# Second attention's value sweep: the one-hots move from VectorE (one wide comparison a half) to GpSimd (eight comparisons a half)

## The chip, the cores and the metric

One core of a Trainium2 chip runs the whole program. The metric is the device time of one execution in microseconds (us), the median of several runs. The engines are named as the profile names them: PE is TensorE (PEld its weight loads), DVE is VectorE, ACT is ScalarE, POOL is GpSimd, SP is SyncE, which here issues transfers.

## What is computed

A stack of four graph layers on 3125 nodes of 128 features and 50000 edges, each with a layer norm and a ReLU ahead of it and a residual sum behind it. The change lies in the last step of the third layer, its second attention (2 heads of 128 features, the mean of the heads):

```
alpha = einsum('ehc,ehc->eh', q[dst], k[src]) / sqrt(C)
p = exp(alpha - amax[dst])
denom = segment_sum(p, dst) + 1e-16
out = segment_sum(p[:, :, None] * v[src], dst) / denom[:, :, None]
out = out.mean(axis=1)          # over the 2 heads
return out + x @ Ws + bs
```

The sweep in question computes the weighted segment sum: for each edge, weight of head 0 times its value row plus weight of head 1 times its value row, added up over the edges that end at one node. By then `alpha` holds the finished weights, with the division and the 1/2 of the mean in them.

## The kernel before

Edges are sorted by the node that they end at and padded into 416 tiles of 128 edges, one edge to a partition. Each tile falls into one block of 128 nodes. A segment sum over a tile is a matmul on PE: a one-hot matrix (128 edges by 128 nodes of the block, a 1 where the edge ends at the node) is the weight operand, the weighted value rows are the moving one, and the product is added into the block's place in PSUM.

Tiles are taken eight at a time (`HU = 8`); eight tiles are called a half, four halves make a pass of the loop, and 13 passes make 52 halves. `m = half_no(i, h)` counts them. All engines run their own loop over the same 52 halves (`each_half`) and meet by semaphores, whose names stand in `ph("...")`. The order of instructions on each engine is the order in which the code is written; nothing reorders them.

In a half of this sweep (the names begin with `L2F`):

- SP loads the value rows of eight tiles, both heads side by side, into a quarter of `ring256` (four quarters, so loads run up to four halves ahead). The left 128 columns of a tile are head 0, the right 128 head 1.
- DVE's `mix` copies the half's weights into `relw` (two slots, used in turn), which lets ACT begin; multiplies head 1 of all eight tiles by its weights in one instruction of 128x1024 elements (line 1814); makes the eight one-hots in one comparison of 128x1024 elements (`one_hots`, line 1157, called at 1816) into one of the two slots of `ohv`, which has to wait until PE has used that slot two halves earlier (`L2F_product`); then waits for ACT and adds head 0 to head 1 (line 1819).
- ACT's `scale_l2f` multiplies head 0, tile by tile, by its weight (line 2091, eight instructions, the weight a per-partition scalar from `relw`).
- PE's `sums_f` waits for the one-hots and for the sum, and does eight matmuls (line 2579), each two instructions in the trace.

POOL has no part in this sweep. Its queue holds, one behind the other, two multiplications of the softmax ahead of the sweep (`weights_of`, line 926) and then the gathers of the fourth layer, which begin with a small copy of indices (line 862) and then wait for that layer's table. `gate` is POOL's way to wait: a wait and an increment of a semaphore that nobody reads.

When the 52 halves are done, PE closes the sums and DVE adds them to the node features (line 1823); from there the fourth layer's norms follow.

Of the kernel before, what the change touches and what calls it, by code (L numbers as in the profile page):

```python
# [25 lines left out]
def gnn_stack(nc, a, out):  # L26
    f32, bf16, i32 = mybir.dt.float32, mybir.dt.bfloat16, mybir.dt.int32
    ALU, ACT, AX = mybir.AluOpType, mybir.ActivationFunctionType, mybir.AxisListType.X
# [10 lines left out]
    HU = 8  # L39
# [34 lines left out]
    with ctx:  # L74
        def sb(name, shape, dt=f32):
            return ctx.enter_context(nc.sbuf_tensor(name, shape, dt))

        def sem(name):
            return ctx.enter_context(nc.semaphore(name))
# [27 lines left out]
        rec = [sb("rec_s", [P, T, RW[0]]), sb("rec_d", [P, T, RW[1]])]  # L107
# [3 lines left out]
        iota_f = sb("iota_f", [P, P])  # L111
# [21 lines left out]
        def carve(at, shape, dt=f32):  # L133
            return view(work, at, shape, dt)
# [29 lines left out]
        ohv = carve(8192, [2 * HU, P])  # L164
# [7 lines left out]
        relw = sb("relw", [P, 2, HU, 5])  # L172
# [223 lines left out]
        def ph(name):  # L396
            if name not in made:
                made[name] = sem(name)
            return made[name]
# [46 lines left out]
        def half_no(i, h):  # L446
            return i * S4 + h
# [18 lines left out]
        def copied(i, h):  # L466
            return targets_loaded(G - 1, h) + (i + 1) * 16
# [7 lines left out]
        def values_copied(i, h):  # L475
            return reloaded(G - 1, h) + -(-(XH - h) // S4) * HU * 16 + (i + 1) * 16
# [4 lines left out]
        def kv_slots(h):  # L481
            return ring512[h // 2][:, (h % 2) * HU:(h % 2 + 1) * HU, :]
# [10 lines left out]
        def tiles_of(i, h):  # L493
            return ds(i * U + h * HU, HU)

        def each_half(eng, half):

            with eng.Fori(0, G) as i:
                for h in range(S4):
                    half(i, h)  # L500
# [268 lines left out]
        def _(pool):  # L769
# [17 lines left out]
            def gate(s, n):  # L787
                pool.wait_ge(s, n)
                pool.sem_inc(s_gate, 1)
# [62 lines left out]
            def gathers(name, o, table, width, landing, *ready):  # L852

                r = rounds[name]
                if name in RING and RING[name] == 0:
                    pool.sem_inc(ph("ring_free"), S4)

                def slots(i, h, again):
                    if again:
                        pool.wait_ge(s_gath[h], (r * G + i) * HU * 16)  # L860
                        pool.sem_inc(s_gate, 1)
                    nc.gpsimd.tensor_copy(idx_slot[:, h * HU:(h + 1) * HU],  # L862
                                          rec[o][:, tiles_of(i, h), 0].bitcast(i32)).then_inc(ph("indices"), 1)

                def fetch(h, ks):
                    for k in ks:
                        to = kv_slots(h)[:, k, :] if name == "L2D" else landing[:, h * HU + k, 0:width]
                        nc.gpsimd.indirect_dma_start(  # L868
                            to, None, table,
                            bass.IndirectOffsetOnAxis(ap=idx_slot[:, h * HU + k:h * HU + k + 1], axis=0)).then_inc(s_gath[h], 16)  # L870

                def half(i, h, nxt, again):
                    gate(ph("indices"), r * G * S4 + half_no(i, h) + 1)
                    if name in RING:
                        gate(ph("ring_free"), RING[name] + half_no(i, h) + 1)
                        if name == "L2A" and not (isinstance(i, int) and i == 0):
                            gate(s_rows[h], copied(i - 1, h))
                        if name == "L2D" and not (isinstance(i, int) and i == 0):
                            gate(s_rows[h], values_copied(i - 1, h))
                        if name == "L2D" and isinstance(i, int) and i == 0 and h >= 2:  # L880
                            gate(ph("n2b_evac"), NB + 2 + (h - 1) * HU)
                    elif not (isinstance(i, int) and i == 0):
                        gate(sig(name, "_product"), nth(name, i, h) + 1)
                    fetch(h, range(0, QU))
                    if nxt:
                        slots(*nxt, again)
                    fetch(h, range(QU, HU))

                slots(0, 0, r > 0)
                for stored, n in ready:  # L890
                    gate(stored, n)
                for h in range(S4):
                    half(0, h, (0, h + 1) if h < S4 - 1 else (1, 0), r > 0 or h == S4 - 1)
                with pool.Fori(1, G - 1) as i:
                    for h in range(S4):
                        half(i, h, (i, h + 1) if h < S4 - 1 else (i + 1, 0), True)
                for h in range(S4):
                    half(G - 1, h, (G - 1, h + 1) if h < S4 - 1 else None, True)
# [25 lines left out]
            def weights_of(n, h):  # L924
                gate(ph("sm_steps"), sm_step(n, "inverse", h))
                nc.gpsimd.tensor_tensor(pw[0:TQ, h, :], pw[0:TQ, h, :], tot[0:TQ, h, :], ALU.mult).then_inc(ph("sm_weights"), 1)
# [46 lines left out]
            gathers("L2D", 1, t_kv, 512, None, (ph("node_rows"), ROWS["n2b"] + 16 * CH))  # L973
            for h in range(2):
                weights_of(2, h)
            gathers("L3", 1, t_h3, F, ring, (ph("node_rows"), ROWS["n3"] + 16 * CH))

        @block.vector
        def _(dve):
            V = nc.vector  # L980
# [175 lines left out]
            def one_hots(out_t, o, i, h, iota=iota_f[:, :]):  # L1156
                return V.tensor_tensor(out_t, rec[o][:, tiles_of(i, h), 1:2].to_broadcast([P, HU, P]),  # L1157
                                       iota.unsqueeze(1).to_broadcast([P, HU, P]), ALU.is_equal)
# [72 lines left out]
            with dve.Fori(0, CH) as i:  # L1231
                s = Steps(dve, ph("node_dve"), i, NLN, DONE["n0"])
# [574 lines left out]
            def mix(i, h):  # L1807

                s = h % 2
                m = half_no(i, h)  # L1810
                v = ring256[:, h * HU:(h + 1) * HU, F:2 * F]
                V.tensor_copy(relw[:, s, :, 1:3], alpha[:, tiles_of(i, h), 0:2]).then_inc(ph("L2F_weights"), 1)
                dve.wait_ge(s_rows[h], values_reloaded(i, h))
                V.tensor_tensor(v, v, alpha[:, tiles_of(i, h), 1:2].to_broadcast([P, HU, F]), ALU.mult).then_inc(ph("L2F_mixed"), 1)
                dve.wait_ge(ph("L2F_product"), m + 1)
                one_hots(ohv[:, s * HU:(s + 1) * HU, :], 1, i, h).then_inc(ph("L2F_onehot"), 1)
                dve.wait_ge(ph("L2F_mixed"), 2 * m + 1)
                dve.wait_ge(ph("L2F_scaled"), m * HU + HU)
                V.tensor_tensor(v, v, ring256[:, h * HU:(h + 1) * HU, 0:F], ALU.add).then_inc(ph("L2F_mixed"), 1)
# [42 lines left out]
        def _(act):  # L1862
# [220 lines left out]
            def scale_l2f(i, h):  # L2083

                s = h % 2
                m = half_no(i, h)
                act.wait_ge(ph("L2F_weights"), m + 1)
                act.wait_ge(s_rows[h], values_reloaded(i, h))
                for k in range(HU):
                    v = ring256[:, h * HU + k, 0:F]  # L2090
                    A.activation(v, v, ACT.Copy, scale=relw[:, s, k, 1:2]).then_inc(ph("L2F_scaled"), 1)  # L2091
# [17 lines left out]
        def _(pe):  # L2109
# [122 lines left out]
            with pe.Fori(0, CH) as i:  # L2232
                pe.wait_ge(ph("node_dve"), DONE["n0"] + i * NLN + NLN)
                for b in range(CB):
                    last = M.transpose(psf[:, b * P:(b + 1) * P], hs[:, b, :], ident[:, :])
# [3 lines left out]
                for b in range(CB):  # L2239
                    last = M.matmul(psf[:, 1024 + b * P:1024 + (b + 1) * P], hT[:, b * P:(b + 1) * P], w01[:, :],  # L2240
                                    start=True, stop=True)
# [60 lines left out]
            for n, bank in enumerate(BANKS):  # L2302
                pe.wait_ge(ph("node_normed"), NORMED["n1"] + bank[-1] + 1)
                for b in bank:
                    last = M.transpose(psum_blocks[:, b, :], h_all[:, b, :], ident[:, :])
# [226 lines left out]
            for n in range(NB):  # L2532
                if n >= 2:
                    pe.wait_ge(ph("n2b_evac"), NB + 2 + max(n - 3, -1))
                last = by_heads(n, ps[:, 4 + n % 4, 0:256], lambda h: wq2[h // 2][:, h % 2, :])
                if n < OVERWRITTEN:
                    last = by_heads(n, ps[:, 4 + n % 4, 256:384], lambda h: ws2[:, h, :])
# [35 lines left out]
            def sums_f(i, h):  # L2573
                m = half_no(i, h)
                blocks = blocks_of(1, i, h)
                pe.wait_ge(ph("L2F_onehot"), m + 1)
                pe.wait_ge(ph("L2F_mixed"), 2 * m + 2)
                for k in range(HU):
                    last = M.matmul(psum_blocks[:, ds(blocks[k], 1), :], ohv[:, (h % 2) * HU + k, :],  # L2579
                                    ring256[:, h * HU + k, F:2 * F].unsqueeze(1), start=False, stop=False)  # L2580
                last.then_inc(ph("L2F_product"), 1)
                pe.wait_ge(ph("L2F_product"), m + 3)
                pe.sem_inc(ph("ring_free"), 1)
# [58 lines left out]
```

## Time and profile before

| | us |
|---|---|
| median of 3 runs (lowest, highest) | 5036.46 (5032.81, 5039.90) |
| the profiled execution, its own time | 5036.57 |
| span of that profile | 5034.6 |
| the sweep: from DVE's first copy of weights to its addition into the node features | 4226.6 to 4437.3 |
| busy over the whole span: PE, DVE, ACT, POOL | 3064.4, 2714.5, 1002.3, 3231.0 |

All times of the trace count from the start of the span. The span is 1.97 us shorter than the execution's own time, and the execution lies 0.11 us above the median. In the rows, a DVE instruction that is issued right behind another starts up to 0.08 us before the one ahead is shown to end; from start to start is what a step costs on its engine.

### The profile page before, as it was taken

The page shows a single profiled execution, that of the slowest core. Times are in us where ns is not written, and L with a number is a line of the kernel's source. Part 1 is how long each engine was busy: PE and PEld are TensorE (multiplying, and loading weights), DVE is VectorE, ACT ScalarE, POOL GpSimd, SP SyncE. Part 2 cuts the span into 40 slices and gives each one's busy share as a digit, 9 for nine tenths or more (in the row PEclk, how much of TensorE's full clock was granted, in tenths as well). Part 3 has the DMA queues.
Part 4 walks back from the last instruction along what each step waited for, and adds up shares of the span by engine and source line. Part 5 has one row for each costly group of instructions (what it writes and reads, how often), then busy time and mean ns, then how long its engine had stood idle before and what let it go on. Part 6 is the DMA issues. An engine that isn't in the chain of part 4 may idle for free.

```text
span 5034.6 us, 72023 instructions
## 1 busy us (share of the span) xinstructions
PE 3064.4 (61%) x16862; PEld 2237.5 (44%) x16868; DVE 2714.5 (54%) x6744; ACT 1002.3 (20%) x3383; POOL 3231.0 (64%) x3618
## 2 busy tenths in 40 slices
PE   6665577884667551444458888588966654533333
PEld 5454466663445451344433333475644333533333
DVE  8667533333454486333349988773166667951111
ACT  2333300000000172000015555472000002630000
POOL 2777777776777773777747777451167771037775
PEclk8555567665787585655569889699987776866565
DMA  2212211113111262333333444352289996721112
GB/s 66 70 30 54 59 52 52 52 52 41 26 26 26 15 109 37 79 80 80 79 61 124 131 128 126 83 162 67 86 283 335 334 334 193 270 73 52 52 52 53
DMA packets 293246, 514.03 MB, mean 102 GB/s; under 512 B 83818, under 2 KB 168672, under 8 KB 286408
## 3 DMA queue, kind: packets, MB, share of 16 engines
q0 software_dynamic: 118112, 235.59, 18.3%
q1 hardware_dynamic: 175056, 277.55, 18.0%
q8 instruction: 31, 0.51, 0.0%
q14 instruction: 47, 0.39, 0.0%
HBM read 410.51 MB, written 102.38 MB: 102 GB/s over the span
## 4 chain that ended last, share of the span: by engine, by line
POOL 36%; issue 25%; PE 16%; DVE 14%; ACT 4%; DMA 3%; DVEq 1%; POOLq 1%; SPq 1%; ACTq 0%; PEldq 0%
POOL work L868 31%; PE ps L2508 3%; POOL acc L868 2%; DVE acc L1700 2%; ACT work L1885 2%; PE ps L2202 1%; PE ps L2146 1%; PE ps L2142 1%; ACT work L2091 1%; PE ps L2292 1%; PE ps L2548 1%; POOL idx_slot L862 1%; DMA work<-t_v,idx_slot 1%; PE ps L2579 1%; DVE work L1382 1%
## 5 line engine op out<-in xcount | busy, mean ns | idle before, releaser
L868 POOL DMA_INDIRECT work<-t_h,idx_slot x832 | 798.9, 960 | 547.8 <-DMA t_h<-acc 305.4
L868 POOL DMA_INDIRECT work<-t_v,idx_slot x832 | 796.9, 958 | 266.7 <-issue 221.9
L2202 PE MATMUL ps<-work 128*128 128x128 f32 (+1 forms) x2496 | 629.8, 409 | 533.9 <-DMA work<-t_h,idx_slot 325.9
L2202 PEld LDWEIGHTS ps<-work 128*128 128x128 f32 x2496 | 522.8, 297 | 579.3 <-issue 579.3
L868 POOL DMA_INDIRECT work<-t_xl,idx_slot x416 | 418.2, 1005 | 124.3 <-issue 110.7
L2476 PE MATMUL ps<-big,work 128*128 x832 | 419.9, 660 | 95.5 <-DVE work L1368 53.0
L806 POOL DMA_INDIRECT rec_by_src<-sc_rec_s,sc_idx x392 | 394.3, 1006 | 113.3 <-issue 103.0
L2548 PE MATMUL ps<-big,work 128*128 x832 | 312.1, 527 | 202.1 <-DVE aS L1762 155.2
L1177 DVE TENSOR_SCALAR big<-iota_f,big 128x128 f32<-128x128 f32 x264 | 83.3, 316 | 536.1 <-PE ps L2221 534.9
L868 POOL DMA_INDIRECT work<-t_kv,idx_slot x208 | 202.8, 975 | 251.9 <-DMA t_kv<-big 173.6
L2548 PEld LDWEIGHTS ps<-big,work 128*128 128x128 f32 x832 | 197.1, 257 | 316.7 <-issue 287.4
L2428 PE MATMUL ps<-work 128*128 128x128 f32 x832 | 195.5, 429 | 211.6 <-DVE work L1577 211.6
L2476 PEld LDWEIGHTS ps<-big,work 128*128 128x128 f32 x832 | 168.0, 210 | 309.3 <-issue 309.2
L1628 DVE TENSOR_TENSOR acc<-ps,work 128x512 f32<-128x512 f32 x416 | 279.2, 682 | 47.9 <-DMA work<-t_h,idx_slot 33.7
L2033 ACT ACTIVATE acc<-acc 128x128 f32<-128x128 f32 x832 | 250.0, 301 | 245.5 <-DVE acc L1628 245.5
L2221 PE MATMUL ps<-big 128*128 128x416 f32 x528 | 290.4, 704 | 0.0
L1157 DVE TENSOR_TENSOR work<-rec_d,ps 128x1024 f32<-128x1024 f32 x52 | 63.2, 1221 | 410.6 <-PE ps L2202 410.1
L2428 PEld LDWEIGHTS ps<-work 128*128 128x128 f32 x832 | 180.9, 330 | 216.2 <-issue 216.2
L2201 PEld LDWEIGHTS ps<-one_column,work 128*128 128x128 f32 x832 | 194.2, 287 | 156.0 <-issue 156.0
L868 POOL DMA_INDIRECT acc<-t_kv,idx_slot x208 | 205.0, 986 | 65.9 <-issue 55.2
L2201 PE MATMUL ps<-one_column,work 128*128 128x1 f32 x832 | 165.2, 268 | 114.6 <-DMA work<-t_v,idx_slot 113.8
L1198 DVE TENSOR_SCALAR work<-iota_f,relw 128x128 f32<-128x128 f32 x832 | 225.6, 366 | 3.8
(519 smaller groups left out, 6498.2 us busy)
## 6 DMA issues: line engine op xcount, KB each, us to landing
work<-rows_of_v_by_position SPq DMA_DIRECT2D x52, 1024.0 KB
work<-relT_by_dst SPq DMA_DIRECT2D x156, 256.0 KB, 3.4
rows_of_h_by_position<-work SPq DMA_DIRECT2D x52, 512.0 KB
work<-rows_of_h_by_position SPq DMA_DIRECT2D x52, 512.0 KB
rows_of_v_by_position<-work SPq DMA_DIRECT2D x26, 1024.0 KB
rows_of_v_by_position<-acc SPq DMA_DIRECT2D x26, 1024.0 KB
work<-t_v,idx_slot POOLq DMA_INDIRECT x832
work<-dloT_by_src SPq DMA_DIRECT2D x52, 256.0 KB
```

The lines of the kernel that those rows point to most:

```text
L806: nc.gpsimd.indirect_dma_start(rec_dram[o], bass.IndirectOffsetOnAxis(ap=sc_idx[:, h * HU + k:h * HU + k + 1], axis=0), sc_rec[o][:, h * H ...
L868: nc.gpsimd.indirect_dma_start(to, None, table, bass.IndirectOffsetOnAxis(ap=idx_slot[:, h * HU + k:h * HU + k + 1], axis=0)).then_inc(s_g ...
L1198: last = V.tensor_scalar(oh[:, h * HU + k, :], iota_f[:, :], pair[:, k, 0:1], pair[:, k, 1:2], ALU.is_equal, ALU.mult)
L1628: V.tensor_tensor(prod[:, k, :].rearrange("p (h c) -> p h c", h=4), q, g, ALU.mult).then_inc(sig("L2A", "_multiplied"), 1)
L2033: ins = A.activation(q, q, ACT.Copy, accum_out=aS[:, s * HU + k, hd:hd + 1])
L2201: M.matmul(weights_sum[:, ds(b, 1)], oh[:, s, :], one_column[:, :], start=False, stop=False)
L2202: ins = M.matmul(psum_blocks[:, ds(b, 1), 0:width], oh[:, s, :], ring[:, h * HU + k, 0:width].unsqueeze(1), start=False, stop=False)
L2221: M.matmul(records_sum, row_oh[:, k, :], column_oh[:, k, :], start=False, stop=False).then_inc(ph("records_added"), 1)
L2428: last = M.matmul(psum_blocks[:, ds(blocks[k], 1), :], oh[:, (h % 2) * HU + k, :], ring140[:, h * HU + k, 0:F].unsqueeze(1), start=False, ...
L2476: M.matmul(q_bank(h, k).unsqueeze(1), ohT[:, s, k * P:(k + 1) * P], big[:, ds(blocks[k], 1), :], start=True, stop=True).then_inc(sig("L2A" ...
L2508: last = M.matmul(to, acc[:, n, h * P:(h + 1) * P], weights(h), start=h == 0, stop=h == 3)
L2548: last = M.matmul(ps[:, k % 4, 0:256].unsqueeze(1), ohT[:, s, k * P:(k + 1) * P], q2[:, ds(blocks[k], 1), :], start=True, stop=True)
```

## The change

POOL makes the one-hots: for each half eight comparisons of one tile (128x128), each against one column of `relw`, which gets the edges' node numbers as a fourth used column. DVE loses its wide comparison and its wait for PE, and gets a second small copy (the node numbers, 128x8) ahead of the copy of the weights; that copy waits until POOL has finished the half two before, whose slot of `relw` it overwrites. The waits of POOL, ACT and PE follow the new counts.

```diff
@@ POOL, behind weights_of(2, h)
+            def one_hots_l2f(i, h):
+                gate(ph("L2F_product"), half_no(i, h) + 1)
+                gate(ph("L2F_weights"), 2 * half_no(i, h) + 2)
+                for k in range(HU):
+                    last = nc.gpsimd.tensor_scalar(ohv[:, h % 2 * HU + k, :], iota_f[:, :], relw[:, h % 2, k, 3:4], None, ALU.is_equal)
+                last.then_inc(ph("L2F_onehot"), 1)
+
+            pool.sem_inc(ph("L2F_onehot"), 2)
+            each_half(pool, one_hots_l2f)
             gathers("L3", 1, t_h3, F, ring, (ph("node_rows"), ROWS["n3"] + 16 * CH))
@@ DVE, mix
+                dve.wait_ge(ph("L2F_onehot"), m + 1)
+                V.tensor_copy(relw[:, s, :, 3:4], rec[1][:, tiles_of(i, h), 1:2]).then_inc(ph("L2F_weights"), 1)
                 V.tensor_copy(relw[:, s, :, 1:3], alpha[:, tiles_of(i, h), 0:2]).then_inc(ph("L2F_weights"), 1)
                 dve.wait_ge(s_rows[h], values_reloaded(i, h))
                 V.tensor_tensor(v, v, alpha[:, tiles_of(i, h), 1:2].to_broadcast([P, HU, F]), ALU.mult).then_inc(ph("L2F_mixed"), 1)
-                dve.wait_ge(ph("L2F_product"), m + 1)
-                one_hots(ohv[:, s * HU:(s + 1) * HU, :], 1, i, h).then_inc(ph("L2F_onehot"), 1)
                 dve.wait_ge(ph("L2F_mixed"), 2 * m + 1)
@@ ACT, scale_l2f
-                act.wait_ge(ph("L2F_weights"), m + 1)
+                act.wait_ge(ph("L2F_weights"), 2 * m + 2)
@@ PE, sums_f
-                pe.wait_ge(ph("L2F_onehot"), m + 1)
+                pe.wait_ge(ph("L2F_onehot"), m + 3)
```

DVE's queue at the first half of the sweep, before (line 1812 is the copy of weights, 1814 head 1's product, 1157 the one-hots, 1819 the sum; `work` is the memory from which `ring256` and `ohv` are carved, `rec_d` holds the edges' node numbers):

```order
L1812 COPY relw<-alpha 128x8x2
L1813 ISA
L1814 ISA [waits rows_moved0]
L1814 TENSOR_TENSOR work<-work,alpha 128x8x128
L1815 ISA
L1157 ISA [waits L2F_product]
L1157 TENSOR_TENSOR work<-rec_d,iota_f 128x1024
L1817 ISA
L1818 ISA [waits L2F_mixed]
L1819 TENSOR_TENSOR work<-work 128x8x128 [waits L2F_scaled]
```

The same place after; lines have moved by ten and one more:

```order
L1823 ISA [waits L2F_onehot]
L1823 COPY relw<-rec_d 128x8
L1824 ISA
L1824 COPY relw<-alpha 128x8x2
L1825 ISA
L1826 ISA [waits rows_moved0]
L1826 TENSOR_TENSOR work<-work,alpha 128x8x128
L1827 ISA
L1828 ISA [waits L2F_mixed]
L1829 TENSOR_TENSOR work<-work 128x8x128 [waits L2F_scaled]
```

The comparison and its wait for PE are gone from between the product and the sum; a copy with a wait for POOL's one-hots stands at the head.

POOL's queue between the softmax's last multiplications and the fourth layer's gathers, before:

```order
L868 DMA acc<-t_kv,idx_slot 128x512 x7
L926 TENSOR_TENSOR acc<-acc 104x512 [waits sm_steps] x2
L862 COPY idx_slot<-rec_d 128x8 [waits gathered0]
L868 DMA work<-t_h,idx_slot 128x128 [waits node_rows,indices]
L868 DMA work<-t_h,idx_slot 128x128 x3
```

And after, with the first of the four halves in the loop's body:

```order
L926 TENSOR_TENSOR acc<-acc 104x512 [waits sm_steps] x2
L498 UNCONDITIONAL_BRANCH
L498 ISA
L788 ISA [waits L2F_product]
L981 TENSOR_SCALAR work<-iota_f,relw 128x128 [waits L2F_weights]
L981 TENSOR_SCALAR work<-iota_f,relw 128x128 x7
L788 REGISTER_ALU
```

The loop with its eight comparisons a half now stands ahead of the index copy of line 862 and of every gather of the fourth layer.

## Rows read from the trace of the kernel before

**Rows 1.** Timeline of one half: start us, duration us, engine, line, operation, count, [idle before].

```profile
4320.71 0.17 DVE L1812 COPY relw<-alpha 128x16 f32 x1
4320.79 1.22 DVE L1814 TENSOR_TENSOR work<-work,alpha 128x1024 f32<-128x1024 f32 x1
...
4321.01 2.44 ACT L2091 ACTIVATE work<-work,relw 128x128 f32<-128x128 f32 x8 [1.47 <-DVE relw L1812]
4321.93 1.22 DVE L1157 TENSOR_TENSOR work<-rec_d,iota_f 128x1024 f32<-128x1024 f32 x1
...
4323.49 1.23 DVE L1819 TENSOR_TENSOR work<-work 128x1024 f32<-128x1024 f32 x1 [0.34 <-ACT work L2091]
4324.63 0.17 DVE L1812 COPY relw<-alpha 128x16 f32 x1
```

**Rows 2.** Groups, 4220 to 4440: shapes, count | busy us, mean ns | idle before, releasers.

```profile
L2091 ACT ACTIVATE work<-work,relw 128x128 f32<-128x128 f32 x416 | 127.2, 388 | 76.1 <-DVE relw L1812 76.1
L2579 PE MATMUL ps<-work 128*128 128x128 f32 x832 | 126.9, 315 | 80.4 <-DVE work L1814 26.1 <-issue 22.9 <-DVE work L1157 19.9
...
L1819 DVE TENSOR_TENSOR work<-work 128x1024 f32<-128x1024 f32 x52 | 63.7, 1224 | 12.8 <-ACT work L2091 12.8
L1157 DVE TENSOR_TENSOR work<-rec_d,iota_f 128x1024 f32<-128x1024 f32 x52 | 63.4, 1219 | 6.5 <-PE ps L2579 6.4
```

**Rows 3.** The sweep's stretch: busy us (instructions) of PE, PEld, DVE, ACT, POOL; clock.

```profile
4226.50:4437.30 210.80, 129.76 (x845) 116.74 (x844) 186.23 (x208) 128.47 (x417) 0.00 (x0) 0.85 0.70 239
```

**Rows 4.** Waits, 4220 to 4440: who waited for whom, us in total, times, longest.

```profile
ACT work L2091 <- DVE relw L1812: 76.1, 52, 2.6
...
DVE work L1819 <- ACT work L2091: 12.8, 44, 0.3
...
DVE work L1157 <- PE ps L2579: 6.4, 8, 1.6
```

**Rows 5.** Timeline of the sweep's end.

```profile
4434.48 2.05 PE L2579 MATMUL ps<-work 128*128 128x128 f32 x16 [1.41 <-issue]
...
4437.31 3.49 DVE L1823 TENSOR_TENSOR x_nodes<-x_nodes,ps 128x3200 f32<-128x3200 f32 x1 [5.15 <-PE ps L2184]
```

**Rows 6.** POOL's one tensor-scalar comparison elsewhere, by line: ns min/median/max, first and last start.

```profile
L921 POOL TENSOR_SCALAR big<-big,tile_cols x8: 470/474/1221, 3178.1 to 3182.6; 104x80 f32<-104x80 f32 x8
```

**Rows 7.** Timeline of these eight: all together, first, fifth; DVE beside the fifth.

```profile
3178.09 5.01 POOL L921 TENSOR_SCALAR big<-big,tile_cols 104x80 f32<-104x80 f32 x8 [3.89 <-ACT tile_cols L1974]
...
3178.09 1.05 POOL L921 TENSOR_SCALAR big<-big,tile_cols 104x80 f32<-104x80 f32 x1 [3.89 <-ACT tile_cols L1974]
...
3180.52 1.22 POOL L921 TENSOR_SCALAR big<-big,tile_cols 104x80 f32<-104x80 f32 x1
...
3180.15 1.31 DVE L1469 TENSOR_TENSOR_SCAN acc<-acc 104x512 f32<-104x512 f32 x1
```

**Rows 8.** Timeline: POOL's index copy beside two DVE instructions, elsewhere.

```profile
2049.49 1.22 DVE L1577 TENSOR_TENSOR work<-work,zE 128x1024 f32<-128x1024 f32 x1
2050.05 0.70 POOL L862 COPY idx_slot<-rec_d 128x8 int32<-128x8 int32 x1
...
2772.11 0.68 DVE L1628 TENSOR_TENSOR acc<-ps,work 128x512 f32<-128x512 f32 x1
...
2772.42 0.20 POOL L862 COPY idx_slot<-rec_d 128x8 int32 x1
```

**Rows 9.** Groups on POOL, whole span, for the price of a width of 128.

```profile
L930 POOL MEMSET acc<- 128x512 f32 x2 | 1.0, 524 | 0.0
...
L781 POOL TENSOR_SCALAR_AFFINE_SELECT ident<-ident 128x128 f32<-128x128 f32 x1 | 0.3, 292 | 0.2 <-POOL big L779 0.2
...
L770 POOL MEMSET ident<- 128x128 f32 x1 | 0.2, 204 | 0.3 <-POOLq L2632 0.3
```

**Rows 10.** Timeline: a small DVE tensor-scalar beside a row of POOL instructions.

```profile
3232.59 2.26 DVE L1414 TENSOR_SCALAR work<-work 128x80 f32<-128x80 f32 x1
...
3234.27 1.04 POOL L940 MEMSET acc<- 128x512 f32 x2
```

## The prediction

> **What bounds the kernel now.** I read the sweep's stretch first, then one half in order of time, then the waits. Over the stretch DVE is busy 186.2 of 210.8 us, ACT 128.5, PE 129.8 and POOL not at all [rows 3]. That looks like a sweep bound by DVE with an idle engine beside it; the order of time says something else. In one half [rows 1] the copy of weights starts at 4320.71, ACT's eight products start at 4321.01 (0.30 later) and last 2.44, DVE's sum starts right behind them at 4323.49 and the next copy at 4324.63 (1.14 later). 0.30 + 2.44 + 0.04 + 1.14 = 3.92, which is the whole half (4320.71 to 4324.63). The chain runs from copy to ACT to sum to the next copy. In the 2.48 us in which ACT works, DVE has head 1's product (1.14 from start to start) and the one-hots (1.22), and is done 0.34 before ACT. So the comparison of line 1157, 63.4 us over the sweep [rows 2], lies beside ACT. The waits say the same: DVE's sum waited for ACT in 44 of 52 halves, 12.8 us in all, and only in 8 halves was the comparison itself late, because PE still held its slot (6.4 us in all) [rows 4]. Taking it off DVE can give back those 6.4 us and no more.
>
> **What the change removes.** 52 comparisons of 1.22 us that end before ACT does: nothing on the chain. With them go the 6.4 us of waits for PE. DVE would then be free 1.2 + 0.3 us in each half, waiting for ACT: that is what is late next.
>
> **What it adds on DVE.** One copy of 128x8 a half ahead of the copy that ACT waits for. The nearest row is the existing copy, 0.08 from start to start [rows 1]. The 52 halves now average (210.8 - 3.5 - 6.4) / 52 = 3.86 us, without the 6.4 of waits for PE and the 3.5 that lie around them (worked out below); with the second copy the chain would be 3.94. The new wait at its head is for POOL's half two before; behind it on DVE stand both copies, the product and the sum, and ACT and PE wait for those.
>
> **What it adds on POOL.** Eight comparisons a half, in a row. The trace has this operation once, eight times 104x80 with a per-partition scalar [rows 6]. Six of the eight took about 0.47; all eight took 5.01, two of them 1.05 and 1.22, so the other six cost (5.01 - 1.05 - 1.22) / 6 = 0.457 from start to start [rows 7]. The new ones are 128 wide. From below, the 48 more columns cost nothing: 0.457. By POOL's memset they cost 48 x (524 - 204) / 384 ns = 0.04 [rows 9], which gives 0.497; if everything scaled with the width, 0.457 x 128 / 80 = 0.73. I take 0.52, close to the memset's slope, since most of 0.457 for 80 columns must be a fixed price. Eight make 4.16 us, already more than the chain's 3.94.
>
> The Trainium skill (GPSIMD Engine Reference, section 4.1) says that a one-input operation on GpSimd runs roughly at line rate. By that and its 1.2 GHz the 128 columns would stream in an estimated 0.11 us, eight in 0.85 us, and POOL would be hidden; the eight rows at 0.47 us for 80 columns do not bear it out for this operation, and the sum does not use it. It is the fourth rival's ground.
>
> **What the two cost each other.** The fifth comparison began 0.37 after a DVE scan that reads two operands from the same memory, and took 1.22 in place of 0.47: 0.75 of blocking; the scan took 1.31 [rows 7]. The index copy of POOL took 0.70 when it began 0.56 into a DVE product of two such operands, and 0.20 beside a DVE instruction whose first operand is PSUM (`ps`) [rows 8]. So POOL stands still while DVE reads two operands outside PSUM. Both passes that DVE keeps in a half, the product and the sum, are of that kind (work<-work,alpha and work<-work, [rows 1]), 128x1024 like the one of line 1577. Each can hold POOL for at most its own 1.14; the measured case cost 0.75, since POOL's instruction ahead of it was still under way when the scan began. I take 0.85, near the measured one but above it, because a pass starts at any point of POOL's instruction. Two make 1.70.
>
> **The sum.** POOL's half is 4.16 + 1.70 = 5.86 us, against 3.94 for the chain DVE-ACT-DVE: POOL becomes the bound, the other engines run up to two halves ahead and then wait for it. Around the 52 halves lie 0.4 at the head (two copies, then POOL's start), 0.3 from POOL's last one-hot to PE's start, 2.05 for PE's eight tiles and 0.78 from there to the addition (4434.48 + 2.05 to 4437.31) [rows 5], 3.5 in all. 52 x 5.86 + 3.5 = 308.2 against 210.8 now [rows 3]: 97.4 us more. All of it is on the path, because the next layer's norms begin with the addition of line 1823. The profiled execution took 5036.6 us of its own (the median of the runs is 5036.5), so the forecast is 5134 us.
>
> Edits at no cost: ACT's and PE's waits are the same waits with other numbers. PE's products took 126.9 us for 52 halves [rows 2], 2.4 each, at a mean granted clock of 0.85 [rows 3]; with the clock at its lower level (1.2 of 2.4 GHz) throughout they could take at most twice the 2.05 of a quick half [rows 5], 4.1, still under 5.86. So PE has left its slot of one-hots when POOL wants it. POOL's index copy for the fourth layer moves behind the sweep; its cover is the norms behind line 1823, and it would cost its 0.2 us if they were gone. SP's loads follow PE's release, four quarters deep.
>
> **Rivals.** *The copies starve.* A small tensor-scalar on DVE (128x80) took 2.26 us while POOL ran one instruction behind the other, and came through only during the memsets that began at 3234.27 [rows 10]. If DVE's two small copies are held in the same way until POOL's run of eight ends, the weights of the next half come late and POOL waits for them: two copies and the hand-over, 0.45 us, on top of each half. 52 x 6.31 + 3.5 = 331.6, 5157 us. The Trainium skill (SBUF — State Buffer, section "Who interferes with whom") counts `copy` among the operations that can take the port pair shared with GpSimd, and lets the later comer wait for the whole instruction; by it a copy would wait for one comparison, a few tenths, which DVE's lead hides. *The comparison scales with its width*: 8 x 0.73 + 1.70 = 7.54, 5221 us. *No blocking*, because these operands do not collide as the scan's did: 8 x 0.52 = 4.16, 52 x 4.16 + 3.5 = 219.8, 5046 us. *Not slower at all*: POOL's half stays under 3.94 us, which decides it; a one-input POOL instruction of 128x128 took 0.292 [rows 9], and 8 x 0.292 + 2 x 0.75 = 3.84. Then the chain keeps its pace, the 6.4 us of waits go and 52 x 0.08 come: 52 x 3.94 + 3.5 = 208.4, 5034 us, no change that can be measured. Against it stand the eight rows at 0.47 for a narrower tile.
>
> **How the numbers follow.** The forecast (POOL bound and blocked) gets 0.70, starving copies 0.12, cost by width 0.06, no blocking 0.05, not slower 0.05, something else 0.02. The forecast's own bounds: below, 8 x 0.457 + 2 x 0.75 = 5.16, 5098 us; above, 8 x 0.52 + 2 x 1.14 = 6.44, 5164 us, or with 0.61, the middle between the memset's slope and the full width, 8 x 0.61 + 1.70 = 6.58, 5171 us. The range is 5090 to 5185, a little beyond either for parts of both together; it holds the forecast and the starving copies, 0.82, and leaves out the rest. A measurement of this kernel can tell about 0.2% (10 us) from no change. "Not slower" and half of "no blocking" fall within it; nothing but a mishap in favour gives more than 10 us, since only 6.4 us of waits are there to win.
>
> **What would show it.** POOL busy almost through the whole sweep, in a stretch of about 308 us; the comparisons of line 981 with a lowest duration near 0.5 and a quarter of them well over 1 us; DVE's waits mostly for POOL (the copy of line 1823), nearly 2 us a half, and ACT idle for more than half of the time; DVE's product and sum stretched by 0.1 or so at most. The forecast is wrong if line 981's shortest is near 0.3 or above 0.7, if long ones are missing (no blocking), or if ACT's idle time is still ended by the chain DVE-ACT with a half of 3.94. Starving copies would show as copies of several us on DVE and POOL idle at each half's start.

## The result, and the profile after

The changed kernel takes 5167.8 us (median; 5165.5 to 5172.8) against 5037.4 for the kernel before: ratio 1.0262, 95% interval 1.0247 to 1.0277, some 130 us slower. The forecast was 5134, in a range of 5090 to 5185. In the profiled execution (span 5163.8) the sweep runs from 4218.6 to 4566.5, 347.9 us against 210.7; behind it both kernels take 597.3. The sweep alone accounts for the loss (in this execution it began 8 us earlier; over all profiles here it begins between 4219 and 4240, with POOL's loop and without it, so nothing is read into that). So below the length of the sweep is compared, from the first copy of weights to the addition into the node features, each from one profile, and the ratio of the times beside it.

The stretch, with the columns of [rows 3]:

```profile
4218.60:4566.50 347.90, 188.50 (x845) 172.60 (x844) 143.73 (x209) 128.47 (x417) 342.22 (x417) 0.60 0.42 145
```

POOL, idle before, is busy 342.2 of 347.9 us, DVE 143.7 in place of 186.2. The mean granted clock of PE falls from 0.85 to 0.60, in a sweep in which PE waits 158.9 us for POOL; at that pace its products still end in time (185.7 us for 52 halves, 3.6 each, against a half of 6.62).

The groups that answer to [rows 2]:

```profile
L981 POOL TENSOR_SCALAR work<-iota_f,relw 128x128 f32<-128x128 f32 x416 | 342.1, 841 | 2.9 <-DVE relw L1824 2.9
L2589 PE MATMUL ps<-work 128*128 128x128 f32 x832 | 185.7, 414 | 158.9 <-POOL work L981 158.9
...
L2101 ACT ACTIVATE work<-work,relw 128x128 f32<-128x128 f32 x416 | 127.2, 388 | 207.8 <-DVE relw L1824 207.8
L1826 DVE TENSOR_TENSOR work<-work,alpha 128x1024 f32<-128x1024 f32 x52 | 63.7, 1226 | 0.1
L1829 DVE TENSOR_TENSOR work<-work 128x1024 f32<-128x1024 f32 x52 | 63.7, 1226 | 75.0 <-ACT work L2101 75.0
```

A mean of 841 ns hides two kinds of comparison. One line's minimum, median and maximum, the view of [rows 6], shows them:

```profile
L981 POOL TENSOR_SCALAR work<-iota_f,relw x416: 590/596/1680, 4219.0 to 4560.5; 128x128 f32<-128x128 f32 x139
```

312 of the 416 take 0.60 (0.577 from start to start), 104 take 1.38 to 1.68 and none lies between: as many long ones as DVE has passes (a product and a sum in each of 52 halves). Which two of eight, the order of time of one half shows (columns of [rows 1]):

```profile
4385.21 0.60 POOL L981 TENSOR_SCALAR work<-iota_f,relw 128x128 f32<-128x128 f32 x1
4385.41 0.19 DVE L1823 COPY relw<-rec_d 128x8 f32 x1 [2.38 <-POOL work L981]
...
4385.54 0.30 DVE L1824 COPY relw<-alpha 128x16 f32 x1
...
4385.76 1.23 DVE L1826 TENSOR_TENSOR work<-work,alpha 128x1024 f32<-128x1024 f32 x1
...
4385.79 1.67 POOL L981 TENSOR_SCALAR work<-iota_f,relw 128x128 f32<-128x128 f32 x1
...
4387.43 1.17 POOL L981 TENSOR_SCALAR work<-iota_f,relw 128x128 f32<-128x128 f32 x2
...
4388.43 1.23 DVE L1829 TENSOR_TENSOR work<-work 128x1024 f32<-128x1024 f32 x1 [1.44 <-ACT work L2101]
...
4388.59 1.53 POOL L981 TENSOR_SCALAR work<-iota_f,relw 128x128 f32<-128x128 f32 x1
...
4392.03 0.19 DVE L1823 COPY relw<-rec_d 128x8 f32 x1 [2.37 <-POOL work L981]
```

The comparison that begins 0.03 after DVE's product takes 1.67, the one that begins 0.16 after DVE's sum 1.53; the two between them 0.60 each. DVE's passes themselves are not stretched (1.23, as before). All 104 long ones end 0.47 to 0.49 after the pass that they met, so what one pays depends on where in the pass it begins. At the head of the half DVE has waited 2.4 us for POOL's half two before; so DVE's order hangs on POOL's, and the two meet at nearly the same points in each half: 0.01 to 0.27 into the product, 0.15 to 0.32 into the sum. The waits sum it up, as in [rows 4]:

```profile
ACT work L2101 <- DVE relw L1824: 207.8, 52, 4.2
...
PE ps L2589 <- POOL work L981: 158.9, 52, 6.3
DVE relw L1823 <- POOL work L981: 117.0, 50, 2.4
DVE work L1829 <- ACT work L2101: 75.0, 52, 1.5
```

DVE, ACT and PE all end up waiting for POOL. From half to half it is 6.62 us.

### The profile page after: what moved, and what is told of

Read it like the earlier page. It is cut to its first block, busy times and chain, and to the rows that moved or that the text cites. A ratio compares the mean times of both kernels' runs of the same rounds, so it can differ in the third digit from the quotient of the medians.

```text
span 5163.8 us, 72649 instructions
## 1 busy us (share of the span) xinstructions
PE 3109.4 (60%) x16862; PEld 2286.1 (44%) x16868; DVE 2673.8 (52%) x6744; ACT 1002.4 (19%) x3383; POOL 3563.2 (69%) x4034
## 4 chain that ended last, share of the span: by engine, by line
POOL 43%; issue 25%; PE 13%; DVE 12%; DMA 2%; ACT 2%; DVEq 1%; POOLq 1%; SPq 1%; ACTq 0%; PEldq 0%
POOL work L868 32%; POOL work L981 6%; PE ps L2518 3%; POOL acc L868 3%; DVE acc L1710 2%; ACT work L1895 1%; PE ps L2156 1%; PE ps L2152 1%; POOL idx_slot L862 1%; PE ps L2302 1%; POOL rec_by_src L806 1%; DVE alpha L1396 1%; DVE work L1392 1%; PE ps L2212 1%; DMA work<-t_v,idx_slot 1%
## 5 line engine op out<-in xcount | busy, mean ns | idle before, releaser
L2486 PE MATMUL ps<-big,work 128*128 x832 | 402.5, 635 | 114.3 <-DVE work L1378 74.1
L2558 PE MATMUL ps<-big,work 128*128 x832 | 311.8, 530 | 199.6 <-DVE aS L1772 144.8
L981 POOL TENSOR_SCALAR work<-iota_f,relw 128x128 f32<-128x128 f32 x416 | 342.1, 841 | 2.9 <-DVE relw L1824 2.9
L2438 PE MATMUL ps<-work 128*128 128x128 f32 x832 | 193.0, 426 | 206.9 <-DVE work L1587 206.9
L2589 PE MATMUL ps<-work 128*128 128x128 f32 x832 | 185.7, 414 | 158.9 <-POOL work L981 158.9
```

The costliest lines, as they stand in the source:

```text
L981: last = nc.gpsimd.tensor_scalar(ohv[:, h % 2 * HU + k, :], iota_f[:, :], relw[:, h % 2, k, 3:4], None, ALU.is_equal)
L2438: last = M.matmul(psum_blocks[:, ds(blocks[k], 1), :], oh[:, (h % 2) * HU + k, :], ring140[:, h * HU + k, 0:F].unsqueeze(1), start=False, ...
L2486: M.matmul(q_bank(h, k).unsqueeze(1), ohT[:, s, k * P:(k + 1) * P], big[:, ds(blocks[k], 1), :], start=True, stop=True).then_inc(sig("L2A" ...
L2558: last = M.matmul(ps[:, k % 4, 0:256].unsqueeze(1), ohT[:, s, k * P:(k + 1) * P], q2[:, ds(blocks[k], 1), :], start=True, stop=True)
```

## The experiments

Sweeps (one profile each) and ratios of all kernels, the ratio always to the kernel before on the same chip:

```
kernel          sweep us   ratio   95% interval
before            210.7
changed           347.9   1.0262   1.0247 to 1.0277
no_compare        204.2   0.9991   0.9981 to 1.0000
psum_weights      286.8   1.0158   1.0141 to 1.0175
no_passes         249.8   1.0083   1.0066 to 1.0100
w64               266.9   1.0114   1.0097 to 1.0131
three             218.1   1.0017   1.0008 to 1.0027
ahead             207.9   0.9999   0.9990 to 1.0008
ahead_split       221.1   1.0012   1.0003 to 1.0021
ahead_blocks      184.5   0.9947   0.9934 to 0.9961
blocks            206.0   0.9991   0.9982 to 1.0001
split_blocks      182.0   0.9941   0.9928 to 0.9955
```

**no_compare: was DVE's comparison worth anything?** The removal alone, on the kernel before:

```diff
-                dve.wait_ge(ph("L2F_product"), m + 1)
-                one_hots(ohv[:, s * HU:(s + 1) * HU, :], 1, i, h).then_inc(ph("L2F_onehot"), 1)
...
+            dve.wait_ge(ph("L2F_product"), 2)
+            one_hots(ohv[:, 0:HU, :], 1, 0, 0)
+            one_hots(ohv[:, HU:2 * HU, :], 1, 0, 1).then_inc(ph("L2F_onehot"), 1)
...
-                pe.wait_ge(ph("L2F_onehot"), m + 1)
+                pe.wait_ge(ph("L2F_onehot"), 1)
```

> The kernel before without VectorE's wide comparison: the one-hots of the first two halves are made once ahead of the sweep and used in all 52 (the later sums are therefore left out in part). Theory: the comparison lies beside ScalarE's products on a chain copy - ScalarE - sum - copy of 3.86 us a half; only the 6.4 us of waits for TensorE go and the two comparisons ahead of the sweep cost 2.4, so about 5033 us, within 0.2% of before, and VectorE's sum waits some 1.5 us a half for ScalarE, about 75 us in all. Rival: the sweep is bound by VectorE's busy time (186 of 211 us), so 50 x 1.22 = 61 us go: about 4976 us.

Measured: 0.9991, and 6.5 us less in the sweep. Its stretch:

```profile
4229.90:4434.10 204.20, 120.75 (x841) 109.44 (x839) 126.85 (x158) 128.46 (x417) 0.00 (x0) 0.91 0.68 247
```

And DVE's wait for ACT:

```profile
DVE work L1817 <- ACT work L2092: 74.4, 52, 1.5
```

59 us of DVE's busy time are gone (186.2 to 126.9) and came back almost whole as waiting for ACT, 74.4 us in place of 12.8. The comparison lay beside ACT; even at no price on any engine the move could have given about 6 us.

**psum_weights: what makes the long comparisons?** The changed kernel, but the weights of DVE's product lie in PSUM:

```diff
-                V.tensor_tensor(v, v, alpha[:, tiles_of(i, h), 1:2].to_broadcast([P, HU, F]), ALU.mult).then_inc(ph("L2F_mixed"), 1)
+                V.tensor_tensor(v, v, ps[:, 7, tiles_of(i, h)].unsqueeze(2).to_broadcast([P, HU, F]), ALU.mult).then_inc(ph("L2F_mixed"), 1)
...
+            link(V.tensor_copy(ps[:, 7, 0:T].unsqueeze(2), alpha[:, 0:T, 1:2]))
```

> The changed kernel, but VectorE's product of head 1 takes its weights from PSUM (one copy of 416 columns ahead of the sweep), so that it reads one operand in place of two from the memory that GpSimd reads; work and order are the same. Theory (a VectorE pass with two such operands stops GpSimd's comparison, 0.98 us each time): one of the two long comparisons of each half becomes a short one, 52 of 416 stay over 1 us, and 52 x 0.98 = 51 us go: about 5117 us. Rival (the long comparisons come from something else in the half, from its start, the copies, ScalarE or the transfers): 104 long ones and about 5168 us as in the changed kernel.

Measured: 1.0158; 52 long comparisons are left in place of 104, one for each sum, and a half takes 5.45 us. Two places in its order of time, the product and then the sum:

```profile
4399.77 1.22 DVE L1826 TENSOR_TENSOR work<-work,ps 128x1024 f32<-128x1024 f32 x1
4399.80 0.60 POOL L981 TENSOR_SCALAR work<-iota_f,relw 128x128 f32<-128x128 f32 x1
...
4402.45 1.23 DVE L1829 TENSOR_TENSOR work<-work 128x1024 f32<-128x1024 f32 x1 [1.45 <-ACT work L2102]
...
4402.70 1.44 POOL L981 TENSOR_SCALAR work<-iota_f,relw 128x128 f32<-128x128 f32 x1
```

A product of the same length (1.22) stops nothing when one operand is in PSUM; the sum, unchanged, still does. This is what the Trainium skill (SBUF — State Buffer, section "Who interferes with whom") states, that a DVE instruction with two SBUF inputs contends with a GpSimd instruction that reads SBUF; the runs agree, with 0.60 against 1.4 to 1.7 us.

By the ratios 52 us of the loss are gone, about the 51 expected; the sweep, from one profile of each on two chips, is 61 us shorter. The remaining long comparison is shorter too (1.40 on average, where the sum's took 1.53 in the changed kernel), because it begins later in the sum, 0.30 in place of 0.16 on average.

The hold can also go the other way. In an early half of this run the sum begins right behind the start of a comparison, and it is the sum that is long, 1.44 in place of 1.23:

```profile
4247.43 0.60 POOL L981 TENSOR_SCALAR work<-iota_f,relw 128x128 f32<-128x128 f32 x1
4247.44 1.44 DVE L1829 TENSOR_TENSOR work<-work 128x1024 f32<-128x1024 f32 x1 [1.39 <-ACT work L2102]
```

Four sums of this run begin with 0.51 to 0.60 of a comparison still to come and take 1.35 to 1.44. In the changed kernel no pass finds more than 0.33 left, and none is stretched.

**no_passes: what is left without blocking?** The changed kernel without DVE's product and sum:

```diff
-                V.tensor_tensor(v, v, alpha[:, tiles_of(i, h), 1:2].to_broadcast([P, HU, F]), ALU.mult).then_inc(ph("L2F_mixed"), 1)
...
-                V.tensor_tensor(v, v, ring256[:, h * HU:(h + 1) * HU, 0:F], ALU.add).then_inc(ph("L2F_mixed"), 1)
+                dve.sem_inc(ph("L2F_mixed"), 2)
```

> The changed kernel without VectorE's product and sum (head 1's weights and head 0 are left out of the result). Theory: no long comparison is left; a half is 8 x 0.577 = 4.62 us, 52 x (6.60 - 4.62) = 103 us go, about 5065 us, and GpSimd is busy without a gap. Rival 1 (the long ones have another cause): about 5168 us. Rival 2 (VectorE's two copies stop GpSimd too, or GpSimd pays for the start of each half): 0.1 to 0.4 us more a half, 5070 to 5086 us.

Measured: 1.0083, a half of 4.71 us. The comparisons by line, and one copy from the order of time:

```profile
L981 POOL TENSOR_SCALAR work<-iota_f,relw x416: 596/600/645, 4235.6 to 4479.6; 128x128 f32<-128x128 f32 x139
```

```profile
4400.16 0.56 DVE L1823 COPY relw<-rec_d 128x8 f32 x1 [4.20 <-POOL work L981]
```

No long comparison remains, so the two passes are the whole of the blocking. The mean half is 0.09 above 4.62 (the median one 0.03): an instruction takes 0.58 in place of 0.577, up to 0.05 more where a copy gets in (645 against 600), and POOL stands idle ahead of six halves, 2.6 us in all. A copy, for its part, can take 0.56 instead of 0.17 (10 of 52 take 0.44 or more), but it is not held for a run of eight. The ratio puts the time at 5079 us on the scale of the first runs (5071 to 5088 by the interval): the second rival's 5070 to 5086, and not the theory's 5065. The sweep accounts for 6 of these 14 us: it takes 249.8, and 52 x 4.62 + 3.5 is 243.7.

**w64: the price of a column.** Comparisons of 64 columns in the changed kernel:

```diff
-                    last = nc.gpsimd.tensor_scalar(ohv[:, h % 2 * HU + k, :], iota_f[:, :], relw[:, h % 2, k, 3:4], None, ALU.is_equal)
+                    last = nc.gpsimd.tensor_scalar(ohv[:, h % 2 * HU + k, 0:64], iota_f[:, 0:64], relw[:, h % 2, k, 3:4], None, ALU.is_equal)
```

> The changed kernel with comparisons 64 columns wide in place of 128 (half of each one-hot is left out). If the comparison costs a fixed price and 2.5 ns a column, as 0.457 at 80 and 0.577 at 128 columns say, it takes 0.417 from start to start; with two blocked ones a half is 3.34 + 1.96 = 5.30 us and the time about 5100 us. If its price is fixed: 5168 us. If it is proportional to the width (0.29): 2.31 + 1.96 = 4.27 and about 5047 us.

Measured: 1.0114; a comparison takes 0.412 from start to start, the half 5.06.

```profile
L981 POOL TENSOR_SCALAR work<-iota_f,relw x416: 432/438/1515, 4239.6 to 4500.7; 128x64 f32<-128x64 f32 x139
```

0.412 at 64 columns, 0.577 at 128, and 0.457 at 80 in another comparison (line 921, `is_ge`, 104 partitions [rows 7]): (0.577 - 0.412) / 64 = 2.6 ns a column on about 0.25 us. The long ones are also shorter here (1.28 to 1.52), so the half fell a little under 5.30.

**three: from which point does POOL decide?** The changed kernel with three comparisons a half:

```diff
-                for k in range(HU):
+                for k in range(3):
```

> The changed kernel, but GpSimd makes only the first three of a half's eight one-hots (the other five keep what the memory held, so the sums are in part left out). GpSimd's half is 3 x 0.577 + 2 x 0.98 = 3.69 us with both blocked comparisons, under the 3.94 of the chain copy - ScalarE - sum. Theory (the later of the two sets the half, and it turns at 3.94): the chain bounds again, the 6.4 us of waits for TensorE go and 52 x 0.08 for the second copy come, about 5034 us by the first runs of before, ratio 0.9995. Rival (GpSimd delays the chain itself, by the wait at the copies or by stretching VectorE's passes): 0.1 us or more a half, ratio 1.001 to 1.004.

Measured: 1.0017, a sweep of 218.1. Most halves take 3.9 to 4.1 us, so the chain is the bound again and the 130 us are gone, as the theory has it; but the sweep is 7 us longer than before, not 2 shorter. Its waits:

```profile
POOL work L981 <- PE ps L2589: 49.2, 31, 3.4
...
ACT work L2101 <- DMA work<-rows_of_v_by_position: 12.7, 5, 3.2
DVE work L1826 <- DMA work<-rows_of_v_by_position: 5.6, 5, 1.7
```

The ratio lies in the rival's range (1.001 to 1.004), for two reasons. From the head of a half to ACT's start it is 0.37 in the median in place of 0.25, so the second copy costs 0.12 a half rather than 0.08; 0.07 is the copy itself, and in 23 halves one of the two copies takes 0.25 to 0.28 beside a comparison in place of 0.17. That part is the rival's. The other part is new: DVE no longer waits for PE, but where PE is late its release of the ring is late too, and five loads arrive after DVE and ACT want them. Four of the five were issued 0.4 us behind products of PE that had taken 3.73 to 3.78, and landed in their usual 4.5; the fifth took 7.5 itself. PE's delay had not gone, it came back as a late load.

**ahead: if the chain is the bound, cut it.** The kernel before, with the next half's copy ahead of the sum:

```diff
-                V.tensor_copy(relw[:, s, :, 1:3], alpha[:, tiles_of(i, h), 0:2]).then_inc(ph("L2F_weights"), 1)
...
                 one_hots(ohv[:, s * HU:(s + 1) * HU, :], 1, i, h).then_inc(ph("L2F_onehot"), 1)
+                if nxt:
+                    weights(*nxt)
```

> The kernel before, with the copy of the next half's weights moved ahead of VectorE's sum, so that ScalarE can go on while VectorE sums. If the chain copy - ScalarE - sum is the bound, it falls apart: ScalarE needs 2.45 us a half, VectorE 0.08 + 1.14 + 1.14 + 1.14 = 3.50 from start to start and becomes the bound; 52 x (3.86 + 0.12 - 3.50) = 25 us less at best, ratio 0.9950, or 0.9965 if TensorE's late slots and the loads take some of it. Rival (VectorE's busy time bounds the sweep already, or the transfers do, 239 GB/s over the sweep): no change, ratio 0.999 to 1.001.

Measured: 0.9999. A miss, and one with a cause: 32 of 51 halves do take 3.48 to 3.60 us, but 14 take 4.3 to 5.3. Waits, and PE's order of time across a slow stretch:

```profile
DVE work L1157 <- PE ps L2584: 19.2, 18, 1.7
...
ACT work L2096 <- DMA work<-rows_of_v_by_position: 12.1, 11, 1.5
```

```profile
4269.92 3.78 PE L2584 MATMUL ps<-work 128*128 128x128 f32 x16 [1.47 <-DVE work L1157]
4275.11 2.05 PE L2584 MATMUL ps<-work 128*128 128x128 f32 x16 [1.41 <-DVE work L1157]
4278.53 2.05 PE L2584 MATMUL ps<-work 128*128 128x128 f32 x16 [1.38 <-issue]
```

PE's half is its products plus about 1.4 us in which it loads eight block numbers into registers before it looks at its semaphores: 2.05 + 1.38 = 3.43 at the upper level of the clock (4275.11 to 4278.53, granted clock 1.00), 3.78 + 1.41 = 5.19 at the lower one (4269.92 to 4275.11, granted 0.50 in the products). So PE is a second bound right behind the chain; `ahead_blocks` below tests it.

**ahead_split: the change in small.** With the copies ahead, POOL makes two of eight one-hots, DVE six, and the product takes its weights from PSUM:

```diff
-                for k in range(HU):
+                for k in range(HU - 2, HU):
...
+                V.tensor_tensor(ohv[:, s * HU:(s + 1) * HU - 2, :], rec[1][:, own, 1:2].to_broadcast([P, HU - 2, P]),
+                                iota_f[:, :].unsqueeze(1).to_broadcast([P, HU - 2, P]), ALU.is_equal).then_inc(ph("L2F_own"), 1)
```

> The copies a half ahead as in the kernel with that change alone, GpSimd makes two of a half's eight one-hots, VectorE the other six in one comparison, and VectorE's product takes its weights from PSUM so that it does not stop GpSimd. VectorE's half: 0.16 + 1.14 + 0.89 + 1.14 = 3.33 us; GpSimd's: 2 x 0.577 + at most 2 x 0.98 = 3.11, hidden. If VectorE bounds: 0.17 us a half less than with the copies ahead alone, 9 us, ratio 0.993 to 0.995. Rival: GpSimd or the transfers (1 MB a half) hold it at the same time as the copies ahead alone, or above.

Measured: 1.0012, the rival's side. PE is still in the way: DVE waits for it in 29 halves (33.1 us), ACT for late loads in 18 (24.7 us), and 17 of 51 steps take 4.9 to 5.4 us. What part POOL's own share has in this, the run does not show.

**ahead_blocks and blocks: take PE's loading out of its turn.** On `ahead`, and on the kernel before:

```diff
-                blocks = blocks_of(1, i, h)
+                blocks = blocks or blocks_of(1, i, h)
...
                 last.then_inc(ph("L2F_product"), 1)
+                to_come = blocks_of(1, i, h + 1) if h < S4 - 1 else None
                 pe.wait_ge(ph("L2F_product"), m + 3)
...
```

> The copies a half ahead, and TensorE loads the block numbers of the next half (halves 1 to 3 of a pass) ahead of its wait for its own products, so that the 1.4 us of loading lie beside the matmuls. With the copies ahead alone a half took 3.48 us where TensorE kept up, and 4.4 to 5.3 where its products took 3.78 at the lower clock plus 1.4 of loading. Theory (TensorE's turn of products and loads is the second bound): its half falls to about 2.3 to 4.1 us, most halves take 3.48, and 52 x (3.98 - 3.48) = 26 us go at best: ratio 0.995 to 0.998. Rival (the transfers, 1 MB a half, hold it): ratio 0.999 to 1.001 and waits for the loaded rows in most halves.

> The kernel before with TensorE's early loading of block numbers alone. Theory: only the comparison's 6.4 us of waits for TensorE go, since the chain copy - ScalarE - sum still takes 3.86 us a half: ratio 0.9985 to 0.9995.

Measured: `ahead_blocks` 0.9947, a little beyond the 0.995 expected at best, and `blocks` 0.9991, as expected. Together the two edits give what neither gives alone (0.9999 and 0.9991). The stretch of `ahead_blocks` and two of its rows, one half apart:

```profile
4229.80:4414.40 184.60, 116.62 (x846) 104.31 (x846) 181.43 (x209) 128.54 (x417) 0.00 (x0) 0.94 0.78 273
```

```profile
4302.20 0.16 DVE L1808 COPY relw<-alpha 128x16 f32 x1
...
4305.68 0.17 DVE L1808 COPY relw<-alpha 128x16 f32 x1
```

All but the first two of the 51 steps are 3.48 or 3.49 us, the copy, the sum, the product and the comparison right behind one another (0.07 + 1.14 + 1.14 + 1.13). The wait of DVE for PE is gone, ACT waits once for a load (1.1 us), which speaks against the transfers, and DVE is busy 181.4 of 184.6: now it is the bound. The granted clock is 0.94, against 0.86 in `ahead`. The version leaves no work out and is faster than both kernels, than the one before by some 27 us.

**split_blocks: does POOL's help pay once nothing else is in the way?** `ahead_split` with the early loading:

> The kernel with GpSimd at two of eight one-hots, copies a half ahead and the product's weights in PSUM, now with TensorE's early loading of block numbers too. VectorE's half from start to start is 0.16 + 1.14 + 0.89 + 1.14 = 3.33 us against 3.48 without GpSimd's help, GpSimd's 2 x 0.58 + at most 2 x 0.98 = 3.12. If GpSimd can take that share without cost, 52 x 0.15 = 8 us less than with copies ahead and early block numbers: a sweep of 177 us, ratio 0.993. Rival (blocking, the transfers or the extra copies eat it): a sweep of 184.5 us or more, ratio 0.9947 or above.

Measured: 0.9941, a sweep of 182.0, 2.5 us under `ahead_blocks` where 8 were expected; the two ratios' intervals overlap, so a gain of POOL's help is not shown by the times. Most halves take 3.28 to 3.40, the rest is lost to late loads and to PE:

```profile
POOL work L981 <- PE ps L2600: 77.8, 39, 4.4
...
ACT work L2111 <- DMA work<-rows_of_v_by_position: 12.8, 11, 1.3
```

## Why the prediction was right, and where it was off

- **"The comparison of line 1157 lies beside ACT ... can give back those 6.4 us and no more."** Right: `no_compare`, 6.5 us in the sweep.
- **"POOL becomes the bound, the other engines run up to two halves ahead and then wait for it."** Right: POOL busy 342.2 of 347.9 us, DVE's and PE's waits for line 981.
- **"What the two cost each other."** The mechanism is right: two long comparisons in every half, one long one fewer for each DVE pass that loses its second SBUF operand (`psum_weights`), none without passes (`no_passes`). The size was off: 0.98 a pass (1.577 less the short ones' 0.595), not 0.85. The measured 0.75 that I leaned on was a case in which POOL's instruction began 0.37 after DVE's; in the half shown they begin 0.03 and 0.16 after, and the earlier one begins, the more it pays. "A pass starts at any point of POOL's instruction" is the part that failed: DVE waits for POOL at each half's head, so they meet at the same early points again and again.
- **"I take 0.52, close to the memset's slope, since most of 0.457 for 80 columns must be a fixed price."** This is the step that failed most: 0.577. A memset reads nothing and costs 0.83 ns a column; the comparison costs 2.6, on a fixed 0.25 (`w64`). The price lay inside the bounds (0.457 to 0.73), but I took the wrong neighbour inside them.
- **The sum.** 8 x 0.577 + 2 x 0.98 = 6.58, with 6.62 measured, against 5.86. Of the 40 us that the sweep is longer than forecast (347.9 against 308.2), 8 x 0.057 x 52 = 24 come from the comparison's price and 2 x 0.13 x 52 = 14 from the blocking. Both misses point the same way, so nothing cancelled; the time stayed in the range because the range had been drawn from rows on both sides.
- **"Starving copies."** Did not come true: copies of 0.17 to 0.20 and 0.18 to 0.30 us in the changed kernel, 0.56 at most in `no_passes`, within one comparison.
- **"DVE's product and sum stretched by 0.1 or so at most", "lowest duration near 0.5", "nearly 2 us a half" of waiting for POOL.** Right, 0.59, and 2.3 (117.0 / 50).
- **The rival "not slower", 52 x 0.08 against 6.4 us.** `three`, which puts POOL under the chain, is 1.0017, not 0.9995: the second copy costs 0.12, and the waits for PE return as late loads. The point from which it decides held, the time there did not.
- **What I did not see ahead of `ahead`:** [rows 2] already show PE idle 80.4 us, 22.9 of it under "issue", beside the chain. That the loading of registers sits in PE's turn and makes PE the next bound was to be read there.

## What to carry to other kernels

An engine that is busy nine tenths of a stretch need not set its pace: read one period from start to start, and add up the pieces that follow one another. Work moved to an idle GpSimd is priced by its own operation at two widths, not by another one's slope, and each VectorE pass that reads two operands from SBUF is added to it, the more the earlier in the pass the work begins (0.98 of 1.22 us here); an operand in PSUM avoids that. Before a chain is cut, look for the engine right behind it: here neither shortening the chain nor freeing TensorE's turn showed anything alone, and both together gave 0.5%.

## What the runs showed of the hardware that was not expected

In the changed kernel the blocking falls on GpSimd alone: a comparison was held for 0.8 to 1.1 us by a VectorE pass of 1.22, while the passes in 52 halves took 1.226 on average beside GpSimd's comparisons and 1.218 to 1.224 in the kernel before. That is a matter of where they meet, and not a rule: in `psum_weights` sums that began with 0.51 to 0.60 of a comparison still to come took 1.35 to 1.44, in `w64` 24 products that began with 0.37 of 0.44 to come took 1.32, and in `ahead_split` products with one operand in PSUM that began with 0.55 to come took 1.21, as ever.

GpSimd's one-input comparison costs 2.6 ns a column (0.412 and 0.577 us at 64 and 128). An estimate of 0.83 ns comes from the 1.2 GHz and the rough line rate of the Trainium skill (GPSIMD Engine Reference, sections 1 and 4.1). That is a third of the measured price, and the measurement decides.

TensorE's 16 matmul instructions of a half took 2.05 us at the upper level of the clock and 3.78 at the lower one; over the sweep the granted clock was 0.60 in the changed kernel, where TensorE waited 158.9 us for GpSimd, 0.85 before, and 0.94 with the copies ahead and early block numbers.
